# Two layers of graph convolution: SyncE fetches 12 of 1612 gather tiles row by row

**Profiler page.** How to read it: one execution, slowest core, us unless ns; L and a number is a source line. 1 busy time by engine, 2 the same in 40 slices (tenths; PEclk the granted TensorE clock), 3 DMA queues, 4 the chain that set the end, 5 groups by cost and what they waited for, 6 DMA issues and landing times.

```text
span 2084.3 us, 31761 instructions
## 1 busy us (share of the span) xinstructions
PE 1555.5 (75%) x7611; PEld 1309.1 (63%) x7611; DVE 1683.0 (81%) x2038; ACT 1465.4 (70%) x1702; POOL 1533.8 (74%) x1627
## 2 busy tenths in 40 slices
PE   7778878787877778787866677676776678776766
PEld 5666666666666666666655566565665566665655
DVE  6888888888888888888867777787777788787787
ACT  3777777777777777776756777677676777676766
POOL 3777777777777777777747777777777777777775
PEclk9887878888888887888878888889787987788887
DMA  9767666676767676666647676666666666666674
GB/s 280 187 162 175 170 168 171 170 174 164 175 169 173 164 179 164 169 170 174 171 129 171 160 173 156 165 164 166 162 165 166 161 168 163 166 161 166 159 174 108
DMA packets 173117, 350.96 MB, mean 168 GB/s; under 512 B 54177, under 2 KB 86306, under 8 KB 172962
## 3 DMA queue, kind: packets, MB, share of 16 engines
q0 software_dynamic: 77376, 211.39, 39.3%
q1 hardware_dynamic: 95298, 138.99, 28.3%
q10 hardware_dynamic: 416, 0.27, 0.0%
HBM read 332.81 MB, written 17.69 MB: 168 GB/s over the span
## 4 chain that ended last, share of the span: by engine, by line
POOL 27%; issue 21%; PE 19%; DMA 16%; DVE 11%; SPq 3%; DVEq 2%; POOLq 1%; ACT 1%
POOL gathered L609 27%; PE ps L1253 12%; DMA gathered<-source_table,src_i 10%; DMA src_i<-src_cols 5%; PE ps L1274 4%; DVE work L919 3%; DVE message L930 3%; DVE work L910 2%; DVE onehot L945 2%; PE ps L1302 1%; DVEq L1035 1%; SPq L403 1%; DVE left L899 1%; PE ps L1305 1%; SPq L409 1%
## 5 line engine op out<-in xcount | busy, mean ns | idle before, releaser
L609 POOL DMA_INDIRECT gathered<-source_table,src_i x1612 | 1527.0, 947 | 535.4 <-issue 493.5
L1253 PE MATMUL ps<-right,left 128*128 128x256 f32 x3224 | 1033.1, 477 | 426.3 <-DVE message L930 415.9
L1253 PEld LDWEIGHTS ps<-right,left 128*128 128x128 f32 x3224 | 726.5, 235 | 594.0 <-DVE message L930 281.0
L696 ACT ACTIVATE ps<-work 128x1024 f32<-128x1024 f32 x404 | 414.4, 1026 | 498.2 <-DVE work L910 495.0
L910 DVE TENSOR_TENSOR work<-ps,gathered 128x1024 f32<-128x1024 f32 x404 | 490.1, 1213 | 143.5 <-DMA gathered<-source_table,src_i 107.9
L1274 PEld LDWEIGHTS ps<-onehot,message 128*128 128x128 f32 x3224 | 490.5, 220 | 34.9 <-DVE message L930 5.8
L919 DVE SCALAR_TENSOR_TENSOR work<-work,ps 128x1024 f32<-128x1024 f32 x404 | 489.0, 1210 | 28.7 <-issue 25.4
L1274 PE MATMUL ps<-onehot,message 128*128 128x64 f32 x3224 | 468.9, 296 | 4.5 <-DVE message L930 4.5
L702 ACT ACTIVATE ps<-ps 128x1024 f32<-128x1024 f32 x404 | 406.4, 1006 | 12.8
L700 ACT ACTIVATE ps<-ps 128x1024 f32<-128x1024 f32 x404 | 395.1, 978 | 0.1
L685 ACT ACTIVATE ps<-work 128x512 f32<-128x512 f32 x404 | 242.5, 600 | 79.4 <-DVE work L919 51.8
(11 more groups left out here) (83 smaller groups left out, 249.0 us busy)
## 6 DMA issues: line engine op xcount, KB each, us to landing
dst_b<-dst_row SPq DMA_DIRECT2D x136, 384.0 KB
left<-edge_feats SPq DMA_DIRECT2D x136, 384.0 KB, 4.6
gathered<-source_table,src_i POOLq DMA_INDIRECT x1612
right<-target_table SPq DMA_DIRECT2D x136, 64.0 KB
source_table<-pair_tables SPq DMA_DIRECT2D x33, 128.0 KB
target_table<-pair_tables SPq DMA_DIRECT2D x33, 128.0 KB
source_table<-gathered SPq DMA_DIRECT2D x5, 640.0 KB, 5.2
target_table<-work SPq DMA_DIRECT2D x4, 640.0 KB, 3.8
```

The lines of the kernel that those rows point to most:

```text
L609: pool.indirect_dma_start(out=gathered[:, slot, k * C:(k + 1) * C], out_offset=None, in_=source_table[layer][0:nodes, :], in_offset=bass.I ...
L696: nc.scalar.activation(half, z[:, h, 0:width], ACT.Abs).then_inc(act_step, 1)
L1253: last = nc.tensor.matmul(ps[:, Z_AT[h] + k * C:Z_AT[h] + (k + 1) * C], left[:, q, e:e + P], right[:, layer, q, :], start=True, stop=True)
```

**Timings so far.**

- median of 3 runs: 2088.78 us (2087.16 to 2089.16)
- profiled execution, its own time: 2086.48 us
- its span: 2084.3 us
- busy: GpSimd (POOL): 1533.8 us, 74%
- busy: VectorE (DVE): 1683.0 us, 81%
- busy: TensorE (PE), granted clock: 1555.5 us, 75%, 0.83
- busy: ScalarE (ACT): 1465.4 us, 70%
- SyncE's waits for products (L504 on L1253): 1239.7 us, 132 times
- indirect gathers (L609): 1612

**Task.**

```python
def _cgconv(x, src, dst, edge_attr, Wf, bf, Ws, bs, gamma, beta, rmean, rvar):
    z = jnp.concatenate([x[dst], x[src], edge_attr], axis=-1)
    msg = jax.nn.sigmoid(z @ Wf + bf) * jax.nn.softplus(z @ Ws + bs)
    summed = jax.ops.segment_sum(msg, dst, num_segments=n)
    cnt = jax.ops.segment_sum(jnp.ones((dst.shape[0],), x.dtype), dst, num_segments=n)
    out = summed / jnp.maximum(cnt, 1.0)[:, None]
    out = (out - rmean) * jax.lax.rsqrt(rvar + BN_EPS) * gamma + beta
    return out + x
```

**Change tried.** In each layer six tiles (the last of the third quad of groups 15, 25, 35, 45, 55 and 65) are no longer gathered by GpSimd. SyncE loads their node numbers from a small list in SBUF, and fetches each of the 128 rows with a DMA of its own into `spare_rows`. The 128 rows of one tile are spread over eight groups (four pairs): in each, four parts (at four places of the step) of one register load of four numbers and four DMAs. In the two groups after that SyncE fetches none. VectorE adds the spared tile with an instruction of its own (128x256), after the other three. The loops of SyncE, GpSimd and VectorE have ten groups in their body in place of two.

```diff
--- before.py
+++ after.py
@@ -38,6 +38,18 @@
 BANK = 512
 EPS = 1e-5
 LAYERS = 2
+EARLY = 6
+CYCLE = 5
+ROUNDS = 6
+
+
+def spare_group(r):
+
+    return EARLY + 2 * CYCLE * (r + 1) - 1
+
+
+def spare_tile(r):
+    return spare_group(r) * GROUP + GROUP - 1
 
 
@@ -151,6 +163,8 @@
         slot_i = sb("slot_i", [P, 2], I32)
         all_onehot = rows[:, :, :].rearrange("p b f -> p (b f)")
 
+        spare_rows = rows[:, 0:2, :].rearrange("p b f -> p (b f)")
+        spare_ids = rows[0:1, 2:2 + ROUNDS, :].rearrange("p b f -> p (b f)").bitcast(I32)
         node_ids = residual[:, 0:NODES]
         mean_all = work[:, :, :].rearrange("p s c -> p (s c)")
@@ -303,8 +319,17 @@
 
             return USES - (1 if q == 1 and h > 0 else 0)
 
-        def rows_value(layer, q, h, i):
-
+        def rows_value(layer, q, h, i, at=None):
+
+            if q == 1 and h == QUADS - 1:
+                total = 16 * QUAD * slot_uses(q, h) - 16 * ROUNDS
+                if at is None:
+                    if i < EARLY // 2:
+                        return 16 * QUAD * (i + 1) + layer * total
+                    at = divmod(i - EARLY // 2, CYCLE)
+                j, m = at
+                own = 16 * QUAD * (EARLY // 2 + m + 1) - 16 * (m == CYCLE - 1)
+                return j * (16 * QUAD * CYCLE - 16) + (own + layer * total)
             before = 16 * QUAD * slot_uses(q, h)
             if q == 1 and h == 0:
@@ -360,6 +385,19 @@
                 step(2 * i + 1, 1, i)
             for g in range(GROUPS - tail, GROUPS):
                 step(g, g % 2, g // 2)
+
+        def run_cycles(eng, step, rounds, tail):
+
+            for g in range(EARLY):
+                step(g, g % 2, g // 2, None)
+            with eng.Fori(0, rounds) as j:
+                for m in range(CYCLE):
+                    i = j * CYCLE + (EARLY // 2 + m)
+                    step(2 * i, 0, i, (j, m))
+                    step(2 * i + 1, 1, i, (j, m))
+            for g in range(EARLY + 2 * CYCLE * rounds, GROUPS):
+                j, m = divmod(g // 2 - EARLY // 2, CYCLE)
+                step(g, g % 2, g // 2, (j, m) if j < ROUNDS else None)
 
         def is_sorted(eng):
 
@@ -495,7 +533,23 @@
             def group_traffic(layer):
 
 
-                def step(g, q, i):
+                def fetch(q, at, part):
+
+                    if at is None or at[1] == CYCLE - 1:
+                        return
+                    j, m = at
+                    r0 = (2 * m + q) * 16 + part * 4
+                    if r0 == 0:
+                        sp.wait_ge(z_added, j * (6 * CYCLE) + (6 * CYCLE) + (3 * EARLY - 6 * CYCLE + layer * QL))
+                    sp.sem_inc(loads_open, 1)
+                    _, ids = nc.values_load_multi_w_load_instructions(
+                        spare_ids[0:1, bass.ds(j * P + r0, 4)], engines=[mybir.EngineType.SP],
+                        min_val=0, max_val=nodes - 1)
+                    for d in range(4):
+                        sp.dma_start(spare_rows[r0 + d:r0 + d + 1, :], source_table[layer][bass.ds(ids[d], 1), :])\
+                            .then_inc(spare_landed, 16)
+
+                def step(g, q, i, at):
                     known = isinstance(g, int)
                     ahead, n = g + 2, layer * QL
                     more = not (known and g + 2 > LAST_GROUP)
@@ -506,21 +560,25 @@
                         if layer == 0 and known and g == EARLY - 1:
                             target_in_dram(layer)
                         load_window(layer, ahead, q)
+                    fetch(q, at, 0)
                     if not (known and g + 3 > LAST_GROUP):
                         sp.wait_ge(spread_ready, g + (layer * GROUPS + 2))
                         sp.sem_inc(loads_open, 1)
                         load_targets(g + 3, 1 - q)
+                    fetch(q, at, 1)
                     if layer == 0 and q == 1 and not (known and (g < 3 or g == LAST_GROUP)):
                         store_part(i - 1, 0, pair_tables)
                     if more:
                         for h in range(QUADS):
-                            sp.wait_ge(rows_landed[3 * q + h], rows_value(layer, q, h, i))
+                            sp.wait_ge(rows_landed[3 * q + h], rows_value(layer, q, h, i, at))
                             sp.sem_inc(loads_open, 1)
                         load_sources(layer, ahead, q, i + 1)
+                    fetch(q, at, 2)
                     if layer == 0 and q == 1 and not (known and (g < 3 or g == LAST_GROUP)):
                         store_part(i - 1, 1, pair_tables)
                     if layer and q == 1 and not (known and g < 3):
                         store_output(i - 1)
+                    fetch(q, at, 3)
 
                 def finish():
                     if layer == 0:
@@ -534,6 +592,8 @@
             store_table(0, 0, source_table[0])
             flag = is_sorted(sp)
             with sp.If(flag == 1):
+                wait_taken(sp, ("t", 0, UNITS - 1))
+                sp.dma_start(spare_ids, spare_src.rearrange("(a e) -> a e", a=1)).then_inc(spare_ids_landed, 16)
                 for u in range(UNITS):
                     store_unit(0, 1, target_table[0], u)
                     if u == 1:
@@ -552,8 +612,9 @@
                         load_window(layer, 1, 1)
                         sp.wait_ge(spread_ready, layer * GROUPS + 1)
                         load_targets(2, 0)
+                    sp.wait_ge(spare_ids_landed, 16)
                     step, finish = group_traffic(layer)
-                    run_groups(sp, step, EARLY, 4)
+                    run_cycles(sp, step, ROUNDS - 1, 4)
                     if layer == 0:
                         load_first(layer + 1)
@@ -604,7 +665,8 @@
                         elif layer:
                             pool.wait_ge(z_added, layer * QL)
                         pool.sem_inc(gather_open, 1)
-                        for k in range(tiles_of(g, h)):
+                        spared = at is not None and at[1] == CYCLE - 1 and q == 1 and h == QUADS - 1
+                        for k in range(tiles_of(g, h) - spared):
                             t = h * QUAD + k
                             pool.indirect_dma_start(
                                 out=gathered[:, slot, k * C:(k + 1) * C], out_offset=None,
@@ -635,7 +697,7 @@
                 for layer in range(LAYERS):
                     if layer:
                         pool.wait_ge(sources_stored, 16 * PAIRS)
-                    run_groups(pool, gathers(layer), 2)
+                    run_cycles(pool, gathers(layer), ROUNDS, 2)
             with pool.Else():
                 nc.gpsimd.iota(node_ids[:, :], [[1, NODES]], base=0, channel_multiplier=0,
                                allow_small_or_imprecise_dtypes=True).then_inc(nodes_listed, 1)
@@ -901,12 +963,20 @@
                                             window_ids[0:WINDOW, bass.ds(g, 1)], None, ALU.is_equal)\
                         .then_inc(spread_ready, 1)
 
-                def add_rows(n, k, s, r, tiles):
+                def add_rows(n, k, s, r, tiles, spared=None):
                     if layer == 0 and isinstance(n, int) and n < RING:
                         stages_stored(r * QC, (r + 1) * QC)
                     dve.wait_ge(z_ready, n + 1)
                     dve.wait_ge(rows_landed[s], k)
                     at, width = Z_AT[r], tiles * C
+                    if spared is not None:
+                        width = width - C
+                        nc.vector.tensor_tensor(z[:, r, 0:width], ps[:, at:at + width], gathered[:, s, 0:width],
+                                                ALU.add)
+                        dve.wait_ge(spare_landed, spared * (16 * P) + (16 * P + layer * 16 * P * ROUNDS))
+                        nc.vector.tensor_tensor(z[:, r, width:width + C], ps[:, at + width:at + width + C],
+                                                spare_rows, ALU.add).then_inc(z_added, 1)
+                        return
                     nc.vector.tensor_tensor(z[:, r, 0:width], ps[:, at:at + width], gathered[:, s, 0:width], ALU.add)\
                         .then_inc(z_added, 1)
...
@@ -1052,7 +1122,8 @@
                         n = g * QUADS + h + QBASE
                         s = 3 * q + h
                         tiles = QUAD
-                        add_rows(n, rows_value(layer, q, h, i), s, h, tiles)
+                        ends = at is not None and at[1] == CYCLE - 1 and q == 1 and h == QUADS - 1
+                        add_rows(n, rows_value(layer, q, h, i, at), s, h, tiles, at[0] if ends else None)
                         if q == 0 and h == 0:
                             at_pair["firsts"] = windows_of(i)
                         before, mine, latest, _ = at_pair["firsts"]
@@ -1175,7 +1246,7 @@
             with dve.If(flag == 1):
                 for layer in range(LAYERS):
                     step, finish = messages(layer)
-                    run_groups(dve, step, EARLY)
```

(8 more changed lines are left out.)

**After the run.** Slower: a run takes 17.3% more time than it did.

The changed kernel takes 2448.26 us (median of 4 runs, 2445.07 to 2455.01) against 2087.97 us for the kernel before in the same comparison: a ratio of 1.1732, interval 1.1718 to 1.1746. It is 360 us slower.

A forecast was written before the change was run, and what follows sets the result against it. GpSimd's gathers were taken to bound both layers: 2088.8 us, less 15.0 for 12 gathers left out, plus 3 allowed for the list of sources holding GpSimd up, gives 2076.8; forecast 2077 us, range 2070 to 2106.

The forecast's parts named there:

- What GpSimd bounds and what is saved: GpSimd's gathers, without a gap, bound both layers; 12 gathers fewer at 1.25 us each save 15.0 us.
- SyncE's time: On SyncE, four fetch parts near 2.7 us each, some 11 us, plus 3 to 5 us own issues, just fit 15 us.
- The two groups without a fetch catch up: In each ten groups, eight fetching groups just fit SyncE's time, and the two without a fetch catch up.
- The late list: SyncE's list of sources, behind two fetch parts, comes 5.4 us later and could hold GpSimd up; 3 us allowed in all.
- The strongest way to the other side: SyncE, late every spell, holds GpSimd up 2.5 us beyond the saving, twelve times: about 2119 us; slower by over 0.2%: 0.34.
- VectorE's second add: On VectorE, the spared tile's own add costs some 0.2 us twelve times, which its slack should take.

**Why the prediction was wrong.**

- **The main cause.** SyncE, which issues the loads for every group, became the engine that sets the pace. While it fetched rows, a pair of groups took it 38.9 us (about 38 in the second layer), and GpSimd gathers a pair in 30 us. SyncE's waits for products fell from 1239.7 to 280.7 us, the lists of source nodes came late, and GpSimd stood still before nearly every fetching group (4.6 us in the first layer and 3.5 in the second, by the median of its waits over 0.6 us), 369 us in all beyond its ordinary intervals. With the fetches taken out and all else left, the kernel took 2110.6 us in place of 2448.3 (1.010 times the kernel before, in place of 1.173): some 340 us are theirs. With half of the fetches kept, behind the list, it took 2101.0 us.
- **What GpSimd bounds and what is saved: right, as far as it went.** GpSimd did set the end before (1.25 us per gather, no gaps), and 12 gathers are 15 us of its time. But without any fetch the kernel was 20 us slower and not 15 us faster: what the longer loops cost outweighed the saving.
- **SyncE's time: the term of the sum that was mis-sized, and the step that failed.** The prediction took 2.7 us for one part of a fetch (one register load, four row DMAs; four parts per group) and 3 to 5 us for SyncE's own issues, and held that a fetching group just fits into 15 us; by its own upper figure, 11 + 5 us, it did not. A part measured 3.2 us, though a row's DMA itself was shorter than assumed (0.228 us against 0.34). The register load took 0.46 us and not 0.27, and from the end of the issue before it to the first row DMA 1.72 us passed, where the register load and the five operations came to 1.02 us. SyncE's own work was 38.9 - 8 x 3.2, about 13 us per pair, where two groups had been given 6 to 10 us. That figure stood on no row: in the kernel before, SyncE's own work in the first layer took 11.0 us per pair (150 us less 94.9 us of waits, for five pairs), and in the changed kernel its register load for the target window grew from 0.276 to 0.618 us besides. So a fetching group took SyncE 19.5 us and did not fit into 15. Adding durations of instructions left out what lies between them on a sequencer.
- **"The two groups without a fetch catch up": wrong in kind.** SyncE could catch up there, GpSimd could not. It was without idle time before, so a wait in the eight fetching groups can't be made up in the other two: in the whole trace it gathered no pair of groups in less than 30.0 us, its pace before. For a unit that has no slack the account must close in every group, not on the mean of ten. And the mean did not close either: 4 x 38.9 us is already more than the 150 us that ten groups took.
- **The late list: the right wait, 3 us in place of some 370.** The prediction named as the danger that the list of sources, behind two parts of the fetch, is issued 5.4 us later, and hoped that an emptier queue would let it land sooner. It did land soon (1.8 us after its issue, against 4.1 us in a group of the kernel before), but the issue came 7.4 us later: 10.7 and 12.2 us after the step began (first and second group of a pair), against 3.2 and 4.8 before. Position alone is not the main cause: with all fetches moved behind the list the kernel still took 2411.9 us. It counts when SyncE has time: half of the rows fetched ahead of the list took 2153.4 us, behind it 2101.0, and most of that difference stands just behind the turns of VectorE's long loop.
- **The strongest way to the other side** in the prediction was this mechanism: SyncE, late in every spell (eight groups with row fetches and two without), holds GpSimd up. It was put at 2.5 us per spell more than the saving; it was 30 us per spell (360 us over 12), the cost of the longer loops included.
- **VectorE's second add: twice its size, and of no weight.** The prediction took 0.2 us for the add of a spared tile; it took 0.415 us, twelve times. It held nothing up, as was expected: VectorE did not wait before it, and GpSimd's six waits named for it, 1.8 us in all, are ordinary intervals.
- **Left out altogether: the loops of ten groups.** The kernel before with VectorE's loop alone made ten groups long took 2110.0 us against 2087.4, with SyncE's and GpSimd's loops made long 2087.8. With VectorE's long loop, VectorE stood still 3.0 to 6.5 us ahead of its first add at all ten turns (before, no add waited so long other than at the start of a layer), and in the first layer GpSimd 2.6 to 5.1 us some 18 us later. That the standstill is code that has to be brought in again is read from the queue of instructions, 16 packets before and 76 in that run, of which one or more start during each of the ten standstills, and from its place at the turn; no run took the transfer away by itself. The Trainium skill, "Runtime: NRT & Kernel Launch", section "Instruction fetch mechanics", says that a taken branch whose target is not among the two pages held makes the engine wait for that page to be fetched; by that rule a loop whose body no longer fits pays at every turn, and the trace agrees for VectorE, with 3.0 to 6.5 us a turn. For SyncE and GpSimd the packets rose too (65), and no time was lost.
- **What stays open.** Without any fetch one expects 2090.6 (the kernel before, beside it) + 22.6 (VectorE's long loop) - 15 = about 2098 us, and 2103 to 2117 were measured. The trace shows where most of the rest is: in the first layer GpSimd waited 21 us beyond its ordinary intervals, as with VectorE's loop alone made long (22 us), but in the second layer 8.5 us more, where that run has none. Why the second layer waits when all three loops are long was not tested.

**What to carry to other kernels.**

Before work is moved to an engine that looks idle, count its sequencer's time in the groups that get the work, from start of step to start of step, and with the gaps between register loads, address arithmetic and issues; compare it with the period of the engine that has no slack, group by group. If the work still fits, put it behind whatever the bounding engine waits for. A loop body that is made five times longer is a change of its own: try it alone.

**What was not expected of the hardware.**

A register load on SyncE took 0.27 us in the kernel before, and by the median 0.46 us (numbers of rows) to 0.62 us (target window) in the kernel with the row fetches. Within that kernel the load for the target window took 0.61 to 0.73 us in every step that comes right behind a part of a fetch, and 0.27 to 0.30 us in the others but the very first; with the fetches taken out it was 0.27 us again. Why, no run shows. A DMA of one 1 KB row held SyncE's queue for 0.228 us, that of a list of 128 x 48 bytes for 0.34 to 0.36 us; but four rows with their address arithmetic took 1.5 us, 0.41 us from one to the next. A turn of a ten-group loop cost VectorE 3.0 to 6.5 us of standing still, and SyncE and GpSimd nothing that reached the end.
